# Three rounded passes for most products of the routed experts, in an eight-core decoder kernel

## What was changed

Of the 28 weight blocks of the routed experts 23 are split, and their products take three fp32r passes; blocks 9, 10, 11, 16 and 17 (half of the input products of step 2, the output weights of steps 0 and 1) stay fp32. The turned rows `xT` are split as well, and kept whole besides. Low halves are now written over the raw block (`w_lo` has the address of `raw`, with 12 slots), so that a split block's slot comes free when TensorE has used it and no longer when VectorE has read it; `w_hi` has 8 slots where it had 4. The splits of blocks 0 to 5 are placed in the cross attention ahead; those of the others between the other operations of ScalarE and VectorE. The casts of a step stand ahead of the read of the turned hidden rows.

```diff
-SPLIT_SLOTS = 4
+HIGH_SLOTS = 8
...
-        self.raw = ctx.enter_context(nc.sbuf_tensor("w_raw", [P, RAW_SLOTS, BLOCK], F32))
-        self.w_hi = ctx.enter_context(nc.sbuf_tensor("w_hi", [P, SPLIT_SLOTS, BLOCK], F32R))
-        self.w_lo = ctx.enter_context(nc.sbuf_tensor("w_lo", [P, SPLIT_SLOTS, BLOCK], F32R))
+        with ExitStack() as first_name:
+            self.raw = first_name.enter_context(nc.sbuf_tensor("w_raw", [P, RAW_SLOTS, BLOCK], F32))
+        self.w_lo = ctx.enter_context(nc.sbuf_tensor("w_lo", [P, RAW_SLOTS, BLOCK], F32R))
+        self.w_hi = ctx.enter_context(nc.sbuf_tensor("w_hi", [P, HIGH_SLOTS, BLOCK], F32R))
...
-                sp.wait_ge(*self.raw_free(n - RAW_SLOTS))
+                sp.wait_ge(*self.used_by[n - RAW_SLOTS])
...
+    def project_halves(self, pe, out, blocks, n, norm=None):
+        per_block = KC // len(blocks)
+        for k in range(KC):
+            if k % per_block == 0:
+                self.stream.ready(pe, blocks[k // per_block])
+            if norm is not None and k % 2 == 0:
+                norm.high_ready(pe, k // 2)
+            col = k % per_block * n
+            w_hi, w_lo = self.stream.halves(blocks[k // per_block], col, col + n)
+            pe.matmul(out, self.xT_hi[:, k, :], w_hi, start=k == 0, stop=False, skip_group_check=True)
+            pe.matmul(out, self.xT_hi[:, k, :], w_lo, start=False, stop=False, skip_group_check=True)
+        for k in range(KC):
...
+            mm = pe.matmul(out, self.xT_lo[:, k, :], w_hi, start=False, stop=k == KC - 1, skip_group_check=True)
+        return mm
...
 # CrossAttention.scalar
         read_query(0)
+        split(0, 1)
         read_query(2)
         exponent(0)
         read_query(3)
+        split(2)
         exponent(1)
+        split(3)
         exponent(2)
...
+            if w == 1:
+                split(4)
             if w == self.U:
                 read_output(0)
         read_output(1)
+        split(5)
 # CrossAttention.vector, at its end
+        if after is not None:
+            core.stream.low(dve, *after.b(0, 1, 2, 3, 4, 5))
...
 # RoutedExperts
+        whole = {9, 10, 11, 16, 17}
+        take = iter([None if i in whole else "dve" for i in range(28)])
...
 # RoutedExperts.tensor, hidden(s), s > 0
-                core.project(pe, bank[:, s % 2, :], self.w12[s][0:2], DM).then_inc(self.h_done, 1)
-                core.project(pe, bank[:, 2 + s % 2, :], self.w12[s][2:4], DM).then_inc(self.h_done, 1)
+                core.project_halves(pe, bank[:, s % 2, :], self.w12[s][0:2], DM).then_inc(self.h_done, 1)
+                if s == 2:
+                    norm.whole_ready(pe)
+                    core.project(pe, bank[:, 2, :], self.w12[2][2:4], DM).then_inc(self.h_done, 1)
+                else:
+                    core.project_halves(pe, bank[:, 2 + s % 2, :], self.w12[s][2:4], DM).then_inc(self.h_done, 1)
...
 # output(s)
+                if s < 2:
                     mm = pe.matmul(bank[:, 7, :], self.hT[:, s % 2, e * P:(e + 1) * P], ...)
+                    continue
+                mm = three_pass(pe, bank[:, 7, :], self.hT_hi[where], self.hT_lo[where], w_hi, w_lo, False, s == self.STEPS - 1 and e == n - 1)
...
 # RoutedExperts.scalar, after
+        stream.high(act, *self.b(6, 7))
         act.wait_ge(self.step, 3)
         nc.scalar.activation(self.score[:], self.score[:], ACT.Exp).then_inc(self.exp_done, 1)
+        stream.high(act, *self.b(8))
+        silu(0)
+        read_turned(0)
+        stream.high(act, *self.b(12))
+        silu(1)
+        stream.high(act, *self.b(13, 14))
+        read_turned(1)
...
+        silu(2)
+        stream.high(act, *self.b(15, 18, 19, 20, 21))
+        read_turned(2)
+        stream.high(act, *self.b(22))
+        silu(3)
+        stream.high(act, *self.b(23, 24, 25, 26))
+        read_turned(3)
+        silu(4)
+        stream.high(act, *self.b(27))
+        read_turned(4)
...
 # RoutedExperts.vector, after
+        stream.low(dve, *self.b(6, 7))
         dve.wait_ge(self.r_done, 1)
...                                            # 17 links of the routing
         biased(0)
         product(0)
+        stream.low(dve, *self.b(8))
         ranks(self.masked[:], E1, self.rank[:])
...
+        biased(1)
+        stream.low(dve, *self.b(12))
+        product(1)
+        stream.low(dve, *self.b(13, 14))
+        biased(2)
+        stream.low(dve, *self.b(15))
+        product(2)
+        stream.low(dve, *self.b(18, 19, 20))
+        biased(3)
+        stream.low(dve, *self.b(21))
+        product(3)
+        turned_low(2)
+        stream.low(dve, *self.b(22, 23, 24, 25))
+        biased(4)
+        turned_low(3)
+        product(4)
+        stream.low(dve, *self.b(26, 27))
+        turned_low(4)
...
 # build: behind the norm of the cross attention
-                norm_x1.ready(pe)
-                ffn1.tensor(pe)
+                ffn1.tensor(pe, norm_x1)
...
-                norm_x1.front(act)
+                norm_x1.highs(act)
+                norm_x1.whole(act)
...
-                norm_x1.back(dve)
+                norm_x1.lows(dve)
```

More of the change, by code:

```diff
@@ L62, in __init__, with block @@
         self.nc, self.flat = nc, flat
-        self.raw = ctx.enter_context(nc.sbuf_tensor("w_raw", [P, RAW_SLOTS, BLOCK], F32))
-        self.w_hi = ctx.enter_context(nc.sbuf_tensor("w_hi", [P, SPLIT_SLOTS, BLOCK], F32R))
-        self.w_lo = ctx.enter_context(nc.sbuf_tensor("w_lo", [P, SPLIT_SLOTS, BLOCK], F32R))
+        with ExitStack() as first_name:
+            self.raw = first_name.enter_context(nc.sbuf_tensor("w_raw", [P, RAW_SLOTS, BLOCK], F32))
+        self.w_lo = ctx.enter_context(nc.sbuf_tensor("w_lo", [P, RAW_SLOTS, BLOCK], F32R))
+        self.w_hi = ctx.enter_context(nc.sbuf_tensor("w_hi", [P, HIGH_SLOTS, BLOCK], F32R))
         self.loaded = [nc.alloc_semaphore(name=f"raw_loaded{i}") for i in range(RAW_SLOTS)]
         self.hi_done = nc.alloc_semaphore(name="w_hi_done")
-        self.lo_done = nc.alloc_semaphore(name="w_lo_done")
-        self.widths, self.used_by, self.offset, self.split_at, self.split = [], [], [0], {}, []
+        self.lo_done = {by: nc.alloc_semaphore(name=f"w_lo_{by}_done") for by in ("dve", "pool")}
+        self.lows = {"dve": 0, "pool": 0}
+        self.widths, self.used_by, self.offset, self.split_at, self.split, self.low_at = [], [], [0], {}, [], {}
         self.n_load = 0
-    def block(self, width, used_by, split=False):
+    def block(self, width, used_by, split=None):
         n = len(self.widths)
@@ L79, in block @@
             self.split.append(n)
-        return n
-    def raw_free(self, n):
-        return (self.lo_done, self.split_at[n] + 1) if n in self.split_at else self.used_by[n]
+            self.lows[split] += 1
+            self.low_at[n] = (self.lo_done[split], self.lows[split])
+        return n
     def load(self, sp, until):
@@ L94, in arrived, with high, remainder, low @@
         engine.wait_ge(self.loaded[n % RAW_SLOTS], 16 * (n // RAW_SLOTS + 1))
-    def high(self, act, n):
-        m, w = self.split_at[n], self.widths[n]
[L98 to L107, removed]
+    def high(self, act, *blocks):
+        for n in blocks:
+            m, w = self.split_at[n], self.widths[n]
+            self.arrived(act, n)
+            if m >= HIGH_SLOTS:
+                act.wait_ge(*self.used_by[self.split[m - HIGH_SLOTS]])
+            self.nc.scalar.copy(self.w_hi[:, m % HIGH_SLOTS, 0:w], self.raw[:, n % RAW_SLOTS, 0:w]).then_inc(self.hi_done, 1)
+    def remainder(self, n):
+        m, w = self.split_at[n], self.widths[n]
+        return self.w_lo[:, n % RAW_SLOTS, 0:w], self.raw[:, n % RAW_SLOTS, 0:w], self.w_hi[:, m % HIGH_SLOTS, 0:w].bitcast(F32)
+    def low(self, dve, *blocks):
+        for n in blocks:
+            dve.wait_ge(self.hi_done, self.split_at[n] + 1)
+            self.nc.vector.tensor_tensor(*self.remainder(n), ALU.subtract).then_inc(self.lo_done["dve"], 1)
+    def low_pool(self, pool, *blocks):
+        for n in blocks:
+            pool.wait_ge(self.hi_done, self.split_at[n] + 1)
+            self.nc.gpsimd.tensor_tensor(*self.remainder(n), ALU.subtract).then_inc(self.lo_done["pool"], 1)
     def ready(self, pe, n):
         if n in self.split_at:
-            pe.wait_ge(self.lo_done, self.split_at[n] + 1)
+            pe.wait_ge(*self.low_at[n])
         else:
@@ L115, in halves @@
     def halves(self, n, start, stop):
-        s = self.split_at[n] % SPLIT_SLOTS
-        return self.w_hi[:, s, start:stop], self.w_lo[:, s, start:stop]
+        s = self.split_at[n] % HIGH_SLOTS
+        return self.w_hi[:, s, start:stop], self.w_lo[:, n % RAW_SLOTS, start:stop]
     def columns(self, n, start, stop):
@@ L156, in project @@
         return mm
+    def project_halves(self, pe, out, blocks, n, norm=None):
[10 more added lines that the diff above has]
+        for k in range(KC):
+            if norm is not None and k % 2 == 0:
+                norm.low_ready(pe, k // 2)
+            col = k % per_block * n
```

(122 more changed lines are left out.)

12 lines of the change are left out of this document (6 added, 6 removed).

## The computation

```python
def _L1_ffn_ref(x, router_w, router_b, router_bias, ew1, eb1, ...):   # DIM 512, INTER 128, E 16
    ...
    scores = softmax(xt @ router_w + router_b) + router_bias
    ...                                        # keep 2 of 4 groups, then the top 2 experts; gate is zero elsewhere
    def step(y, p):
        w1, b1, w2, b2, w3, b3, ge = p
        h = jax.nn.silu(xt @ w1 + b1) * (xt @ w2 + b2)
        return (y + ge[:, None] * (h @ w3 + b3), None)
    y, _ = jax.lax.scan(step, zeros_like(xt), (ew1, eb1, ew2, eb2, ew3, eb3, gate.T))
    z = silu(xt @ sw1 + sb1) * (xt @ sw2 + sb2) @ sw3 + sb3
    return (y + z).reshape(shape)
...
x = _layernorm(x + _L1_xattn_ref(x, ctx_4096, ctx_4096, ...))
x = _layernorm(x + _L1_ffn_ref(x, ...))
```

## Where the time went without the edit

| | before |
|---|---|
| device time, median (lowest) | 373.03 us (372.7) |
| profiled execution, span of its slowest core | 394.5 us |
| spans of the eight cores | 389.9 to 394.5 us |
| PE busy | 373.3 us (95%) |
| DVE / ACT / POOL busy | 176.8 / 147.0 / 37.7 us |
| mean granted TensorE clock, slowest core | 0.910 |
| HBM read | 76.09 MB |
| routed experts, from their first matmul to the last | 332.81 to 389.12 us, 56.3 us |

### Profiler output for the unedited kernel

One profiled execution on the slowest core, in us unless ns is written; L12 is line 12 of the kernel. 1 busy time (PEld: TensorE's weight loads), 2 busy tenths in 40 slices (PEclk: granted clock), 3 DMA queues, 4 the chain that ended last, 5 costly groups with the idle time before them and its releaser, 6 DMA issues.

```text
span 394.5 us, 5990 instructions; the slowest of 8 cores (389.9 to 394.5 us)
## 1 busy us (share of the span) xinstructions
PE 373.3 (95%) x2428; PEld 260.1 (66%) x2428; DVE 176.8 (45%) x335; ACT 147.0 (37%) x301; POOL 37.7 (10%) x40
## 2 busy tenths in 40 slices
PE   7999999999999999978999999999996979999994
PEld 7799998785566569755656566666875756444441
DVE  0052534377468543682533455434464653531222
ACT  1142333256343244364021465455457544110130
POOL 0000000110000003241100232022202131000000
PEclk9988888999888888999998898988899999889989
DMA  7999898017908439986348557687644423775600
GB/s 204 329 333 321 227 342 281 9 34 217 346 20 266 129 139 283 212 246 237 106 159 262 178 178 245 242 233 229 222 137 161 161 103 106 220 261 173 199 0 27
DMA packets 24250, 76.73 MB, mean 194 GB/s; under 512 B 4240, under 2 KB 5008, under 8 KB 23840
## 3 DMA queue, kind: packets, MB, share of 16 engines
q1 hardware_dynamic: 24224, 76.36, 61.3%
HBM read 76.09 MB, written 0.26 MB: 194 GB/s over the span
## 4 chain that ended last, share of the span: by engine, by line
PE 82%; DVE 7%; ACT 4%; issue 2%; DMA 2%; POOL 1%; SPq 0%; DVEq 0%; ACTq 0%; POOLq 0%
PE banks L154 23%; PE banks L357 8%; PE banks L442 8%; PE banks L45 6%; PE banks L47 6%; PE banks L46 6%; PE banks L742 4%; PE banks L1499 4%; PE banks L388 2%; DMA w_raw<-in_weights_dram 2%; PE banks L426 1%; DVE x_prob L992 1%; PE banks L1225 1%; ACT x_prob L933 1%; PE banks L825 1%
## 5 line engine op out<-in xcount | busy, mean ns | idle before, releaser
L154 PE MATMUL banks<-w_raw,xT 128*128 128x512 f32 (+2 forms) x224 | 88.2, 546 | 0.1
L154 PEld LDWEIGHTS banks<-w_raw,xT 128*128 128x128 f32 x224 | 42.7, 200 | 35.7 <-issue 32.7
L106 DVE TENSOR_TENSOR w_lo<-w_raw,w_hi 128x1024 fp32r<-128x1024 f32 (+1 forms) x36 | 42.5, 1209 | 23.5 <-ACT w_hi L101 23.5
L101 ACT CAST w_hi<-w_raw 128x1024 fp32r<-128x1024 f32 (+1 forms) x36 | 36.7, 1043 | 1.2 <-DMA w_raw<-in_weights_dram 0.6
L357 PEld LDWEIGHTS banks<-xT,w_raw 128*128 128x128 f32 x256 | 34.5, 218 | 2.1 <-DMA w_raw<-in_weights_dram 1.2
L357 PE MATMUL banks<-xT,w_raw 128*128 128x128 f32 x256 | 34.8, 303 | 1.0 <-DMA w_raw<-in_weights_dram 1.0
L442 PE MATMUL banks<-l0a_u,w_raw 128*128 128x512 f32 x64 | 33.9, 683 | 0.0
L442 PEld LDWEIGHTS banks<-l0a_u,w_raw 128*128 128x128 f32 x64 | 13.8, 216 | 15.5 <-issue 15.0
L161 PEld LDWEIGHTS banks<-still 128*128 128x128 f32 x160 | 20.4, 204 | 3.0 <-issue 1.9
L161 PE MATMUL banks<-still 128*128 128x128 f32 x160 | 21.0, 287 | 1.1 <-DVE still L598 1.1
L610 DVE TENSOR_TENSOR l0a_qT_lo<-banks,l0a_qT_hi 128x512 fp32r<-128x512 f32 x7 | 4.8, 691 | 31.1 <-ACT l0a_qT_hi L541 31.1
(11 more groups left out here) (203 smaller groups left out, 609.0 us busy)
## 6 DMA issues: line engine op xcount, KB each, us to landing
w_raw<-in_weights_dram SPq DMA_DIRECT2D x125, 512.0 KB, 6.9
w_raw<-in_weights_dram SPq DMA_DIRECT2D x9, 256.0 KB, 6.7
f_b<-in_f_b_dram SPq DMA_DIRECT2D x2, 1152.0 KB, 14.0
l0a_xkT<-in_xkT_dram SPq DMA_DIRECT2D x4, 512.0 KB, 12.9
x_row<-in_x_row_dram SPq DMA_DIRECT2D x1, 1024.0 KB, 10.6
x_bo<-in_x_bo_dram SPq DMA_DIRECT2D x2, 256.0 KB, 11.4
xT<-in_xqT_dram SPq DMA_DIRECT2D x1, 256.0 KB, 2.7
x<-in_x_rows_dram SPq DMA_DIRECT2D x1, 256.0 KB, 14.9
```

The source lines that it names most:

```text
L101: self.nc.scalar.copy(self.w_hi[:, m % SPLIT_SLOTS, 0:w], self.raw[:, n % RAW_SLOTS, 0:w]).then_inc(self.hi_done, 1)
L106: dve.tensor_tensor(self.w_lo[:, m % SPLIT_SLOTS, 0:w], self.raw[:, n % RAW_SLOTS, 0:w], self.w_hi[:, m % SPLIT_SLOTS, 0:w].bitcast(F32), ...
L154: mm = pe.matmul(out, x[:, k, :], self.stream.columns(blocks[k // per_block], col, col + n), start=start and k == 0, stop=stop and k == KC ...
```

## Measured

Faster: a run takes 1.6% less time than it did.

The kernel took 366.3 and 367.7 us, against a median of 372.87 us before (three of four executions took 372.57 to 373.03 us): a ratio of 0.984 with a 95% interval of 0.980 to 0.988, so 5.8 us (4.4 to 7.3) or 1.6% faster. In a later comparison the medians were 376.25 us (11 runs) and 382.52 us (11 runs), again 0.984, 6.3 us. Some executions have one die of the chip, or both, at a lower granted clock and take longer: the first ratio leaves them out, every execution of both kernels in the later comparison is one of them, and of the first four experiments only executions, or cores, at a clock of 0.98 and more are read.

A forecast was written before the change was run, and what follows sets the result against it. TensorE was taken to bound the routed experts, so that shorter passes shorten the kernel if VectorE and ScalarE deliver the halves in time. 9.5 us gained, 1 us given back: about 364.5 us, range 361 to 369.5.

The forecast's parts named there:

- 9.5 us gained by fewer passes: Routed experts: 44 of 54 products in three rounded passes save 9.2 us, or 10.0 us; the sum took 9.5 us.
- 1 us given back: Whole kernel: the amount the sum subtracted from the 9.5 us gained, giving about 364.5 us.
- the one that it gave 0.33: Whole kernel: the case of a time within 2% of before, chance 0.33.
- The costs that the prediction itself listed: Router perhaps 0.2 us; waits in the experts at most 1 to 2 us; end of cross attention 0.3 to 0.5 us.
- 44 products at 0.21 us less each: Routed experts: fp32 product 0.91 us, three rounded passes 0.70 us; 44 x 0.21 = 9.2 us saved.
- a quarter off at an equal clock: Routed experts: the other reading, exactly a quarter saved on the 44 products, 10.0 us.
- Waits for the splits: Routed experts: VectorE runs close to level with TensorE; waits of at most 1 to 2 us in all.
- the lead that hides them: Routed experts: early splits and five whole blocks put VectorE ahead, keeping waits to at most 1 to 2 us.
- The end of the cross attention: Behind its last softmax: six lows, 7.3 us, end about when the norm wants to start; 0.3 to 0.5 us lost.
- Slots that come free later: Weight loads: should cost little, as loads stand twelve blocks ahead; no size given.
- The rival of the prediction: VectorE's in-order queue holds TensorE up 2 us and more every step, first attention's loads stall on slots: 376 us, slower.

The follow-up runs named there:

- the first four experiments: Kernel before again, 371.58 us; before with the new weight stream alone, 372.79; changed kernel with a fourth rounded pass, 377.0 and 376.7; with VectorE's low halves cut, 367.72.

## Afterwards

### Why the prediction was right, and where it was mis-sized

The prediction was 364.5 us, range 361 to 369.5, from 9.5 us gained by fewer passes and 1 us given back. The kernel took 366.3 and 367.7 us, 5.8 us less than before. Direction, range and mechanism held; the size of the main term did not. The likeliest case of the forecast was a gain of over 2% (0.63); what came, 1.6%, is the one that it gave 0.33. That the time lies only about 2.5 us off is in part luck: the gain in passes was 2.5 us too large, and of the 1 us given back only some 0.4 us came (0.3 in the router, 0.12 ahead of the norm). The costs that the prediction itself listed (0.2, up to 1 to 2, and 0.3 to 0.5 us) add up to as much as 2.7 us, of which its sum took 1.

- **The cause of the gain.** TensorE bounds the routed experts (busy for 48.73 of their 48.92 us after the change), and 44 of their 54 products of 512 columns now take three rounded passes (0.70 us) instead of an fp32 product (0.86 us): 44 x 0.16 = 7.0 us. The router costs 0.3 us more, as its narrow passes take 0.11 us each and there are twelve of them. Measured at an equal clock, the stretch from the norm ahead to the norm behind went from 55.69 to 48.92 us, 6.77 us, on every core. With a fourth rounded pass (low by low) added to each of these products it grew by 10.70 us, which is just the passes' own time (10.69 us). Four rounded passes took 0.93 us where the fp32 product took 0.86 us. The Trainium skill states ("FP8 and Floating Point Precision", "TensorE Precision Notes") that true fp32 takes four passes through the array; no run here shows the passes inside an fp32 product, whose records are two matmuls.
- **The term that was mis-sized: 44 products at 0.21 us less each, 9.2 us, or 10.0 us for a quarter off at an equal clock.** The 0.91 us of an fp32 product came from one stretch of eight that took 7.29 us, with a granted clock of 0.97; the 0.70 us of three passes came from one granted 1.00. At full clock the same stretch takes 7.06 us, so 0.23 us of it was the clock. Another 0.19 us is the start behind the gate's product, which the rounded passes pay as well (0.43 us for the first instead of 0.23). Both were counted as savings, eight products being taken for all 44. Elsewhere eight fp32 products take 6.87 us, 0.859 us each, and the term is 7.0 us. The other reading, a quarter at an equal clock, failed too: the ratio is 0.70/0.859 = 0.81 and not 0.75, as a rounded pass of 0.233 us is more than a quarter of 0.859.
- **Waits for the splits, put at 1 to 2 us at most, were near nothing.** VectorE ran close to level, as predicted (busy for 9.40 of 9.65 us in one stretch), yet TensorE waited for nothing. With VectorE's subtractions for the experts' blocks cut to 64 of 1024 columns, the stage did not get shorter (49.01 against 48.93 us).
- **But the lead that hides them is not free.** It comes from the order of ScalarE's queue: with the reads of the turned rows put ahead of the casts, VectorE ran dry for 6.2 us, TensorE waited 5.0 us, and the kernel took 7.9 us more, 384.1 against 376.25 us, about as slow as before the change (382.5) or slower. These three were measured side by side at lower clocks (about 0.95 on the four slower cores), and what the kernel would lose at full clock is open. The prediction said that the early splits and the fp32 blocks give the lead, and never looked at ScalarE's order, which carries it as well.
- **The end of the cross attention, put at 0.3 to 0.5 us, lost 0.12 us.** From the norm ahead of the cross attention to the norm behind it the time went from 23.98 to 24.1 us, and back to 23.97 us with VectorE's low halves cut to 64 columns.
- **Slots that come free later** gave no wait for a load on any core after the first 20 us. With the new weight stream alone and the experts' products as before, one execution took 372.79 us, two of the kernel before 372.32 and 371.58 us. A cost of half a microsecond can't be told from none.
- **From 6.65 us on each core (6.77 less the 0.12 ahead of the norm) to 5.8 us of device time.** The metric follows the slowest core. In the profiled execution one core waited 3.0 us for one of the first weight blocks, was granted 0.83 of the clock in the ten microseconds after, and ended at 365.3 us where the median of the cores was 362.6 us. In the other comparison, with 11 executions each, the gain was 6.3 us. Such a wait of 3 us is seen on one core in the profile of the changed kernel and in that with VectorE's low halves cut; in those of the kernel before the longest such wait is 1.0 us. It lies ahead of the first reuse of a slot, so it was taken for chance, which is argued and not shown; so is its share in the missing microsecond.

The rival of the prediction, 376 us through VectorE's in-order queue holding TensorE up at every step, did not happen as written; the kernel comes near it (384.1 against 382.5 us before, at lower clocks) once ScalarE's casts stand behind its waits for TensorE.

### What to carry to other kernels

Price two forms of an instruction only from rows with the same granted clock and with nothing else in them: here a clock of 0.97 in place of 1.00 added 0.23 us to eight fp32 products and the start behind another product 0.19 us, a third of the 1.3 us that three passes save on eight. When preparation on other engines is meant to be hidden, look for in-order queues in which a wait for the bottleneck stands ahead of work whose input is already there: moving eight casts behind such waits cost 7.9 us here, where 44 cheaper products had gained 6.3 us in the same comparison.

### What the runs showed of the hardware

- A 128x512 fp32 product took 0.859 us at a granted clock of 1.00, a rounded (fp32r) pass 0.233 us. For back-to-back matmuls of 512 columns the Trainium skill gives 215.7 ns from start to start at full clock ("TensorE: Matmul & The Clock Gate", "Wait — 56ns, not 53.3ns?"). The rounded passes, each with a weight load of 188 ns of its own, took 0.233 us, so the trace does not agree for this form.
- With 128 columns a rounded pass took 0.11 us, so that the router in twelve passes (1.29 us) was slower than in four fp32 products (1.01 us, from 11.32 us less twelve products of 0.859).
- VectorE's subtraction of a 128x1024 fp32 block took 1.22 us whether it wrote to a place of its own or over its input. The Trainium skill's formula for fp32 additions, (N+151)/0.96 ns ("VectorE: DVE Perf Modes", "The TRN2 errata — SBUF-src ops pay a fixed extra latency per instruction"), gives an estimate of 1.22 us: the trace agrees.
